# A four-layer fused kernel: blank products while the first tile's recurrence ends, and the first tile's shared chunks in one PSUM pair each

## What was changed

Fourteen blank bf16 products (504 columns, into a part of `acc` that nothing reads) are put on TensorE ahead of the transpose `ae`, and five between it and the first tile's logits. In the first tile's shared chunks `up` goes into one bank of a pair and `side` into the other, with a semaphore of its own for `up`; before, each of the two took a pair. The candidate product of tile 1 (`c1`) and VectorE's use of it come one chunk later. The first tile's gates are transposed and stored at chunk 3 instead of 2.

```diff
--- before.py
+++ after.py
@@ -45,23 +45,30 @@
 
 WARM = 7
 
-GATES_AT, MOD_AT = 2, 4
+WARM_AE, WARM_X1 = 14, 5
+
+MOD_AT = 4
+
+GATES_AT = (3, 2, 2, 2, 2)
 
 RANK_AT = (6, 6, 6, 6, 7)
 LAST_AT = (8, 8, 8, 8, 9)
 SIGMOID_AT = 9
 H_AT, XA_AT, XB_AT, XBT_AT = 3, 5, 6, 8
 
+C1_AT = 1
+
 
 USES = ["f0", "i0", "c0", "f1", "i1", "ae", "logits0"]
 for _t in range(NT):
     for _k in range(NK):
-        if _k == GATES_AT:
+        if _k == GATES_AT[_t]:
             USES.append(f"gates{_t}")
-        USES.append(f"z{_t}.{_k}")
+        if _t > 0 or _k >= NS:
+            USES.append(f"z{_t}.{_k}")
         if _k < NS:
             USES.append(f"g{_t}.{_k}")
-        if _t == 0 and _k == 0:
+        if _t == 0 and _k == C1_AT:
             USES.append("c1")
         if _t == 0:
             USES += {H_AT: ["h"], XA_AT: ["xa"], XB_AT: ["xb"], XBT_AT: ["xbT"]}.get(_k, [])
@@ -76,6 +83,8 @@
 USES += [f"mod{NT - 1}", f"rank{NT - 1}", f"last{NT - 1}"]
 PAIRS = 3
 PLACE = {name: (i % PAIRS, i // PAIRS) for i, name in enumerate(USES)}
+
+UP_BANK, SIDE_BANK = slice(0, BANK), slice(BANK, 2 * BANK)
 
 
 def build(nc, xT, w0, w1, w2, w3, cond, condT, wr, vec, rbias, outT, gates_dram):
@@ -196,6 +205,7 @@
         const_step, ident_ready, tile_mask = sem("const_step"), sem("ident_ready"), sem("tile_mask")
         scan_consts, own_ready, seeded = sem("scan_consts"), sem("own_ready"), sem("seeded")
         filled = [sem(f"pair_filled{i}") for i in range(PAIRS)]
+        up_filled, up_drained = sem("up_filled"), sem("up_drained")
         drained = [sem(f"pair_drained{i}") for i in range(PAIRS)]
         fourth_ready, cl_full, cl_spread = sem("fourth_ready"), sem("cl_full"), sem("cl_spread")
         ln_stats, ln_var, ln_log, ln_rs, ln_out = (sem(f"ln{i}") for i in range(5))
@@ -399,6 +409,11 @@
 
             def activate(t, k):
                 n = TILES[t][1]
+                if t == 0 and k < NS:
+                    a.wait_ge(up_filled, k + 1)
+                    ps = pair[PLACE[f"g0.{k}"][0]][:, UP_BANK]
+                    nc.scalar.activation(act[:, k, 0:n], ps, ACT.Silu).then_inc(up_drained, 1)
+                    return
                 ps, read = wait_filled(a, f"z{t}.{k}")
                 old = (t, k - 4) if k >= 4 else (t - 1, k + NK - 4)
                 if old[0] >= 1 and old[1] in SPLIT:
@@ -468,7 +483,7 @@
                     reciprocal(t + 1)
                 a.preload_act_table_set("silu_and_others")
                 for k in range(NS):
-                    if k == GATES_AT:
+                    if k == GATES_AT[t]:
                         store_gates(t)
                     activate(t, k)
                     if k == (2 if t == 0 else 1) and t + 1 < NT:
@@ -658,6 +673,12 @@
 
             def multiply(t, k):
                 n = TILES[t][1]
+                if t == 0 and k < NS:
+                    v.wait_ge(up_drained, k + 1)
+                    ps, read = wait_filled(v, f"g0.{k}")
+                    nc.vector.scalar_tensor_tensor(out=act[:, k, 0:n], in0=ps[:, SIDE_BANK], scalar=0.5,
+                                                   in1=act[:, k, 0:n], op0=ALU.mult, op1=ALU.mult).then_inc(read, 1)
+                    return
                 wait_drained(v, f"z{t}.{k}")
                 h = act[:, k % 4, 0:n]
                 if k >= NS:
@@ -775,9 +796,8 @@
                         if k == 1:
                             modulate(t - 1)
                     if t == 0:
-                        if k == 0:
+                        if k == 1:
                             candidate(1)
-                        if k == 1:
                             normalise(1)
                     if more:
                         if k == (3 if t == 0 else 1):
@@ -881,10 +901,15 @@
             def fill(t, k):
                 n = TILES[t][1]
                 up, side = (UP + k if k < NS else XUP + k - NS), SIDE + k
+                if t == 0 and k < NS:
+                    ps, full = take_pair(pe, f"g0.{k}")
+                    if k == 0:
+                        pe.wait_ge(w1_in[0], 16)
+                    whole_product(ps[:, UP_BANK], raw_of(up), tile(X, 0), n).then_inc(up_filled, 1)
+                    whole_product(ps[:, SIDE_BANK], raw_of(side), tile(X, 0), n).then_inc(full, 1)
+                    return
                 ps, full = take_pair(pe, f"z{t}.{k}")
                 if t == 0:
-                    if k == 0:
-                        pe.wait_ge(w1_in[0], 16)
                     if k == NS:
                         pe.wait_ge(w1_in[1], 16)
                     whole_product(ps, raw_of(up), tile(X, 0), n).then_inc(full, 1)
@@ -899,10 +924,7 @@
                 if k >= NS:
                     return
                 ps, full = take_pair(pe, f"g{t}.{k}")
-                if t == 0:
-                    whole_product(ps, raw_of(side), tile(X, 0), n).then_inc(full, 1)
-                else:
-                    split_product(ps, *w1_of(side), xs_hi[t % 2], xs_lo[t % 2], n).then_inc(full, 1)
+                split_product(ps, *w1_of(side), xs_hi[t % 2], xs_lo[t % 2], n).then_inc(full, 1)
 
             def collect(t, k, half=None):
                 n = TILES[t][1]
@@ -967,6 +989,10 @@
                     mm = nc.tensor.matmul(ps[:, r * B:(r + 1) * B], w3_sb[:, c:c + P], hT[:, :], start=True, stop=True)
                 mm.then_inc(full, 1)
 
+            def keep_warm(count):
+                for i in range(count):
+                    nc.tensor.matmul(acc[:, NE:BANK], blank[:, 0:P], blank[:, NE:BANK], start=True, stop=True)
+
             pe.wait_ge(blank_ready, 1)
             for i in range(WARM):
                 nc.tensor.matmul(acc[:, 0:BANK], blank[:, 0:P], blank[:, :], start=True, stop=True)
@@ -979,23 +1005,25 @@
             nc.tensor.matmul(d_ps, wsq[:, :], ysq[:, :], start=True, stop=True).then_inc(d_full, 1)
             for m in range(2):
                 project(1, m)
+            pe.wait_ge(cl_spread, 2)
+            keep_warm(WARM_AE)
             pe.wait_ge(ln_out, 1)
             pe.wait_ge(ident_ready, 1)
             ps, full = take_pair(pe, "ae")
             nc.tensor.transpose(ps[:, 0:P], xn[:, :], ident[:, :]).then_inc(full, 1)
-            pe.wait_ge(cl_spread, 2)
+            keep_warm(WARM_X1)
             logits(0)
             pe.wait_ge(d_ready, 1)
 
             for t in range(NT):
                 for k in range(NK):
-                    if k == GATES_AT:
+                    if k == GATES_AT[t]:
                         transpose_gates(t)
                     fill(t, k)
+                    if t == 0 and k == C1_AT:
+                        project(1, 2)
                     if k == 0:
-                        if t == 0:
-                            project(1, 2)
-                        else:
+                        if t > 0:
                             for i in range(NK - LAG, NK):
                                 collect(t - 1, i)
                     if k >= LAG:
```

## The computation

```python
def reference(x, cond, ...):            # x: 128 batches x 32 steps x 128 features, fp32
    # layer 0: gated linear recurrence over the 32 steps
    f, i = sigmoid(x @ Wf.T + bf), sigmoid(x @ Wi.T + bi)
    fn, inn = f / (f + i + EPS), i / (f + i + EPS)
    info = inn * (x @ Wh.T + bh)
    lc = cumsum(log(fn + EPS), steps)
    x = x + cumsum(exp(lc_last - lc_shifted) * info, steps) + exp(lc) * cond
    # layer 1: two shared experts (SiLU, gated), eight routed ones (GELU), the best two weighted
    s = sigmoid(concat(x, cond) @ W_router.T)
    gates = normalised scores of the top 2 of (s + router_bias), zero for the others
    shared = sum over 2 of (silu(x @ w1.T) * (x @ w3.T)) @ w2.T / 2
    routed = sum over 8 of gelu(x @ r_w1.T) @ r_w2.T * gates
    x = x + (shared + routed) / 4
    # layer 2: product with a weight modulated by cond
    x = x + ((x * ys) @ W) * rsqrt((ys * ys) @ (W * W) + EPS)      # ys = cond / sqrt(128)
    # layer 3: per-batch low-rank layer; xa, xb are generated from layernorm(cond)
    return x + x @ (base + xa @ xb.T)
```

## The kernel as it stood

| what | us |
|---|---|
| median of 3 runs (251.82 to 254.72) | 252.3 |
| the profiled execution's own time, and its span | 251.57, 249.6 |
| TensorE busy, VectorE busy, ScalarE busy | 238.0 (95%), 197.7 (79%), 143.5 (57%) |
| share of the chain of waits: TensorE, VectorE, ScalarE | 85%, 10%, 2% |
| TensorE waits for VectorE ahead of the transpose of the normalised `cond` (`ae`) | 3.1 |
| TensorE waits for the first tile's first residual | 1.1 |
| first SiLU of the first tile starts | 24.98 |
| VectorE waits for ScalarE ahead of the expert multiply at 44.02 | 0.67 |
| the second tile's logits start on TensorE (its first residual: 44.63 to 45.85) | 47.19 |
| first product of the second tile's chunks | 57.31 |

### Profiler output for the unedited kernel

The page is one execution under the profiler, slowest core; times in us unless marked ns, Lnnn a source line. Parts: engine busy times, 40 slices in busy tenths (PEclk is TensorE's granted clock), DMA queues, the critical chain, the costliest instruction groups (busy, mean ns, idle before and its releaser), DMA issues.

```text
span 249.6 us, 2593 instructions
## 1 busy us (share of the span) xinstructions
PE 238.0 (95%) x863; PEld 152.8 (61%) x863; DVE 197.7 (79%) x293; ACT 143.5 (57%) x179; POOL 10.7 (4%) x36
## 2 busy tenths in 40 slices
PE   7739999999999999999999999999999999999985
PEld 2325366765675658886755668877565588655643
DVE  2796899779999898799997949988668669847373
ACT  2948549989443476795513558855333498244421
POOL 7700000000000000000000000000000000000000
PEclk9965999999999999999999999999999999999999
DMA  6970072000069101000691010003940020081021
GB/s 181 395 311 0 4 255 83 2 0 0 8 219 402 51 0 42 3 1 0 213 408 60 0 57 27 3 0 106 402 171 0 4 84 0 3 282 54 3 84 42
DMA packets 9164, 24.69 MB, mean 99 GB/s; under 512 B 1344, under 2 KB 2368, under 8 KB 9024
## 3 DMA queue, kind: packets, MB, share of 16 engines
q1 hardware_dynamic: 8832, 24.26, 26.2%
q10 hardware_dynamic: 288, 0.27, 0.3%
q0 software_dynamic: 32, 0.00, 0.1%
HBM read 22.31 MB, written 2.23 MB: 98 GB/s over the span
## 4 chain that ended last, share of the span: by engine, by line
PE 85%; DVE 10%; ACT 2%; issue 2%; DVEq 0%; ACTq 0%
PE pair L846 32%; PE acc L852 19%; PE pair L852 12%; PE acc L846 9%; PE pair L942 5%; PE pair L874 3%; PE pair L967 1%; PE acc L972 1%; DVE act L669 1%; DVE act L666 1%; DVE h_lo L677 1%; PE pair L1052 1%; ACT L449 1%; DVE g_rows L566 1%; DVE Sb L543 0%
## 5 line engine op out<-in xcount | busy, mean ns | idle before, releaser
L408 ACT ACTIVATE act<-pair 128x1024 f32<-128x1024 f32 (+1 forms) x60 | 51.7, 861 | 71.6 <-PE pair L846 67.8
L852 PE MATMUL acc<-act,wd_sb 128*128 128x512 f32 x122 | 58.5, 592 | 0.0
L846 PE MATMUL pair<-xs_hi,w_hi 128*128 128x512 f32 x112 | 48.9, 506 | 0.7 <-DVE w_lo L604 0.5
L666 DVE TENSOR_TENSOR act<-act,g_rows 128x1024 f32<-128x1024 f32 (+1 forms) x30 | 30.2, 1008 | 22.0 <-ACT act L408 21.6
L846 PE MATMUL pair<-xs_hi,w_lo 128*128 128x512 f32 x112 | 36.1, 392 | 0.0
L846 PE MATMUL pair<-xs_lo,w_hi 128*128 128x512 f32 x112 | 36.0, 391 | 0.0
L852 PEld LDWEIGHTS acc<-act,wd_sb 128*128 128x128 f32 x122 | 23.0, 189 | 17.7 <-issue 14.9
L846 PEld LDWEIGHTS pair<-xs_hi,w_hi 128*128 128x128 f32 x112 | 20.5, 189 | 17.5 <-issue 13.3
L846 PEld LDWEIGHTS pair<-xs_hi,w_lo 128*128 128x128 f32 x112 | 21.0, 188 | 6.2 <-issue 1.9
L846 PEld LDWEIGHTS pair<-xs_lo,w_hi 128*128 128x128 f32 x112 | 21.0, 188 | 4.8
L669 DVE SCALAR_TENSOR_TENSOR act<-pair,act 128x1024 f32<-128x1024 f32 (+1 forms) x20 | 20.0, 1001 | 4.4 <-PE pair L846 3.0
(11 more groups left out here) (167 smaller groups left out, 329.3 us busy)
## 6 DMA issues: line engine op xcount, KB each, us to landing
g_rows<-gates_dram SPq DMA_DIRECT2D x18, 512.0 KB, 6.1
g_rows<-gates_dram SPq DMA_DIRECT2D x12, 256.0 KB, 4.4
w_sb<-gates_dram SPq DMA_DIRECT2D x6, 512.0 KB, 9.0
X<-xT SPq DMA_DIRECT2D x3, 512.0 KB, 10.3
outT<-post SPq DMA_DIRECT2D x3, 512.0 KB, 2.6
w_sb<-w SPq DMA_DIRECT2D x1, 1088.0 KB, 9.5
post<-w SPq DMA_DIRECT2D x2, 512.0 KB, 6.0
w_sb<-gates_dram SPq DMA_DIRECT2D x4, 256.0 KB, 4.6
```

The source lines that it names most:

```text
L408: nc.scalar.activation(act[:, k % 4, 0:n], ps[:, 0:n], ACT.Silu if k < NS else ACT.Gelu).then_inc(read, 1)
L666: nc.vector.tensor_tensor(h, h, gate_rows[e][:, 0:n], ALU.mult).then_inc(gated, 1)
L846: mm = nc.tensor.matmul(ps[:, c], w, x[:, c], start=first and w is w_hi and x is x_hi, stop=last and x is x_lo)
L852: mm = nc.tensor.matmul(ps[:, c], w, x[:, c], start=first, stop=last)
```

## Expected

TensorE, busy nearly without a gap from 17.70 to 57.31 us, was taken as the bound; 0.2 + 1.3, about 1.5 us, gained into tile 1 gave 252.3 - 1.5 = 250.8 us, 8 in 10 between 249.2 and 252.2.

## Measured

New time over old: 0.9919, so faster.

The changed kernel takes 250.13 us (median of 12 runs, 249.80 to 251.49); the kernel before, run in turn with it, 252.07. The ratio is 0.9919, with a 95% interval of 0.9896 to 0.9943: 1.9 us less, between 1.4 and 2.6. The profiled execution took 250.32 us with a span of 248.4.

A forecast was written before the change was run, and what follows sets the result against it.

The forecast's parts named there:

- Blanks end before what TensorE waits for, and the clock holds: Before the first tile's logits: blanks fill 12.6 to 15.5 and 16.1 to 17.1 us, delay nothing; clock expected to hold.
- TensorE alone could gain 3.75 us by the clock, but ScalarE's chain brings the SiLU only 0.9 earlier: First tile: faster logits and products could gain 3.75 us, but the first SiLU comes at about 24.1 instead of 24.98.
- TensorE arrives at the expert chunks 1.9 us earlier: First tile, after the shared chunks: TensorE idles about 1.7 us before 25.5, reaching the expert chunks 1.9 us earlier.
- Gate rows come later, the first gated multiply at about 35.0 instead of 34.58: First tile: gate store behind the epsilon pass, rows 1.9 us later, VectorE's first gated multiply about 35.0 instead of 34.58.
- The second tile's first residual comes only 0.2 us earlier, and the logits of the second tile wait for it, so that only 1.5 us reach tile 1: Start of tile 1: residual, at 44.63 before, about 0.2 us earlier; logits wait for it; gain about 1.5 us.
- the 0.2 and 1.3: Into tile 1: residual 0.2 us earlier plus 1.3 us slack its logits had behind that residual, about 1.5 us.
- Later tiles are unchanged, so the gain stays: After tile 1's start: later tiles unchanged and bound by TensorE, so the 1.5 us stays to the end.
- The way to the other side, the clock falling in TensorE's new wait: Clock drops in the 1.7 us gap, late gate rows hold VectorE 2 us, 1 us reaching the end: 253.3; no chance given.

The follow-up runs named there:

- the pairing alone: The changed kernel with both blank counts at 0, keeping one pair per shared chunk, later c1 and later gates: 251.35 us, ratio 0.9943.
- the blanks alone: The kernel before plus 14 blanks ahead of the transpose and 5 ahead of the first tile's logits; shared products, c1, gates unchanged: 252.39 us, ratio 1.0001.

## Afterwards

### Why the prediction was right, and where steps of it missed

The main cause of the 1.9 us (252.07 to 250.13 us) is that TensorE's start on the first tile's later chunks hangs on the first SiLU of ScalarE, and the change acts on that twice. It brings the SiLU 0.8 us nearer (6.47 us after the start of the logits instead of 7.28), since the logits run at the full clock, in 1.07 us instead of 1.88. And it lets TensorE do chunk 1 as well as chunk 0 ahead of that point. With the pairing alone, without blanks, the stretch from the logits to tile 1 is 0.91 us shorter (38.70 for 39.61) with the SiLU at an unchanged 7.28; the blanks on top of it take another 0.81 (37.89), as much as the SiLU comes nearer. The whole kernel says the same: the pairing alone took 251.35 us where the kernel before took 252.35 in the same series; the blanks alone, with TensorE's wait for the SiLU filled by further blanks, 251.15 for 252.10; both 250.13 for 252.07. The 0.2 us between the 1.72 of the stretch and the 1.9 of the medians were not located.

- *Blanks end before what TensorE waits for, and the clock holds.* Right. The granted clock is 1.00 from 12.8 us on where it was 0.66 and then 0.50, and all 12 executions have a mean of 0.999 or more. The Trainium skill, "TensorE: Matmul & The Clock Gate", Part 1, has the half rate as the default that activity releases; the rows agree, with 0.50 after an idle TensorE and 1.00 with blanks in its place.
- *TensorE alone could gain 3.75 us by the clock, but ScalarE's chain brings the SiLU only 0.9 earlier.* Right, and the heart of the matter: it came 0.8 earlier. TensorE waits 1.53 us for the first multiply (predicted: about 1.7). With ScalarE's rounding of w0 moved out of that chain the SiLU came 0.41 earlier and tile 1 0.37.
- *TensorE arrives at the expert chunks 1.9 us earlier.* Slightly too much: the first expert product started 32.27 - 17.70 = 14.57 us after the logits before and 31.08 - 18.19 = 12.89 after, 1.68 less. A small wait is behind part of it: the product for the low-rank layer takes a pair that VectorE frees only at 30.64.
- *Gate rows come later, the first gated multiply at about 35.0 instead of 34.58.* The number was met (34.97), but by luck: this execution reached the logits 0.49 us later. Counted from them the multiply came 0.10 us earlier (16.88 to 16.78), not 0.4 later. VectorE was ready for it 1.17 us sooner than before (its scan ended 15.78 us after the logits instead of 16.95), and the wait of 1.00 us for the rows only took that back.
- *The second tile's first residual comes only 0.2 us earlier, and the logits of the second tile wait for it, so that only 1.5 us reach tile 1.* This step missed. The residual came 0.55 us earlier (44.63 to 44.08), or 1.04 when counted from the logits, since the multiply ahead of it was not late and VectorE's later wait of 0.67 us fell away. The prediction put the rows 1.9 us later, as much as their store; but their reads were issued 1.44 us behind the store (30.26 to 31.70) instead of 2.12 (28.16 to 30.28). The residual ended 0.70 us before TensorE wanted it, so nothing waited. With the store moved ahead of ScalarE's epsilon pass VectorE's wait for the rows disappeared, the residual came another 0.64 us earlier, and the stretch to tile 1 stayed at 37.89 us: in the changed kernel VectorE's part was not on the path. The 1.72 us that reached tile 1 are thus TensorE's own gain, carried on from its 1.68 at the expert chunks, and not the 0.2 and 1.3 that the forecast added up to 1.5.
- *Later tiles are unchanged, so the gain stays.* Right: 192.3 us from tile 1 to the end in both profiles.
- *The way to the other side, the clock falling in TensorE's new wait.* It did not happen with the wait of 1.5 us. With the blanks alone, where the wait is 2.52 us, it did: the clock was low from 26.5 to 29.9 us, and the kernel took 252.39 us, no less than before.

What stays open: in the profile of the pairing alone the clock rose 5.0 us after the start of the logits, in the two of before 7.5 and 6.9 us after it. The order of the products did not make that difference, as TensorE had done the same products after the logits up to the rise; what did is not known. How much of the pairing's 0.91 us hangs on the early rise is open too, since TensorE would have reached chunk 2 later without it. The times speak for a gain of about 1 us at like mean clocks: in one series the pairing alone has a median of 251.19 us in eight executions with a mean clock of 0.986, and took 252.15 and 252.37 in two with 0.980, where the kernel before has medians of 252.18 (16 executions) and 253.39 (9). But two executions are few, and the mean clock does not tell where the low stretch lies. And the pairing was only run together with the later candidate product and the later gates.

### What to carry to other kernels

A clock that is held through an idle stretch pays only where TensorE's next work does not hang on another engine: here 3.75 us (half of the 7.5 us that ran at the half clock) shrank to 0.8, the part that was on ScalarE's way to the first SiLU. The other half came from giving TensorE work that needs nothing from that SiLU. So read from the chain of waits which engine sets the next start, and hold the clock and free the buffers together: the pairing alone gave 1.0 us, the blanks alone 0.95 with TensorE's wait for the SiLU filled too, and nothing without that.

### What the runs showed of the hardware

- The clock can fall after a wait has ended: with the blanks alone TensorE worked again from 25.15 us, and the fall came at 26.5.
- When the clock falls differs between executions of one kernel: at 14.9 us in one profile of before and at 18.2 in the other, in idle stretches that began at 12.8 and 13.4 us.
- A fixed number of blanks does not hold the clock in every execution. In the changed kernel it held in all 12; with the same blanks, no pairing and TensorE's later wait filled, two of 11 had a mean clock of 0.987, and in the one that was profiled the blanks ended 1.38 us ahead of the transpose and the clock fell at 19.8 us, though TensorE had taken up work again at 17.46.
- At the start of a program the recorded clock may not tell the pace. In the profile of the changed kernel the window from 4.4 to 5.5 us has a granted clock of 1.00, but the weight loads take 0.34 us, as in stretches with 0.50; they fall to 0.19 at 6.9 us. Four of the other profiles show a load of 0.34 us at 5.3 us too; the two of the kernel before have 0.19 there. Rows of the timeline:

```profile
5.35 0.34 PEld L872 LDWEIGHTS pair<-X,w_sb 128*128 128x128 f32 x1 [0.52 <-issue]
6.20 0.34 PEld L872 LDWEIGHTS pair<-X,w_sb 128*128 128x128 f32 x1 [0.52 <-issue]
6.89 0.19 PEld L872 LDWEIGHTS pair<-X,w_sb 128*128 128x128 f32 x1 [0.34 <-issue]
```

That start cost 0.93 us at the second sigmoid (6.58 to 7.51) and 0.49 at the logits, and explains why two profiled executions are compared from a common event and not by their spans.
